# First attention: twelve sums of absolute weights in slots 9 to 22 in place of slots 6 to 22

## The edit

`share(j, n, 12)` hands out twelve items over n slots. Before, the sums stand in slots 6, 7, 9, 10, 12, 13, 15, 16, 18, 19, 21 and 22; after, in slots 9, 10, 11, 12, 14, 15, 16, 17, 19, 20, 21 and 22. The loads, the ring of three buffers and all other work of the slots keep their code.

```diff
     def vector(self, dve, slot, slots):
-        first, within = 5, 18
+        first, within = 8, 15
         for k in share(slot - first, within, len(self.halves)) if first <= slot < first + within else ():
 
             dve.wait_ge(self.loaded[k % self.RING], 16 * (k // self.RING + 1))
             dve.tensor_reduce(self.sums[:, k:k + 1], self.raw_of(k), AX.X, ALU.add,
                               apply_absolute_value=True).then_inc(self.summed, 1)
```

## What the kernel has to compute

```python
def _L0_attn_ref(x, Wq, bq, Wk, bk, Wv, bv, Wo, bo):
    q = (x @ Wq + bq).reshape(B, S, H, D)
    k = x @ Wk + bk
    v = x @ Wv + bv
    attn = jax.nn.softmax(jnp.einsum('bnhd,bmd->bnhm', q, k) * scale, axis=-1)
    return jnp.einsum('bnhm,bmd->bnhd', attn, v).reshape(B, S, H * D) @ Wo + bo

def ternary_quant(w):                      # layer 1; layer 2 is alike
    scale = jnp.mean(jnp.abs(w)) + EPS
    q = jnp.clip(jnp.round(w / scale), -1.0, 1.0) * scale
...
x = _layernorm(x + _L0_attn_ref(x, ...), axis=-1)
x = _layernorm(x + _L0_ffn_ref(x, ...), axis=-1)
```

## Baseline

| | us |
|---|---|
| time, median of 3 runs | 583.57 (583.22 to 584.82) |
| profiled execution, its own time | 583.46 |
| its span on the slowest core (core 7) | 581.7 |
| spans of the other cores | 576.4 to 579.6 |
| TensorE busy in the span | 480.6 (83%) |
| VectorE busy | 425.7 (73%) |
| ScalarE busy | 300.0 (52%) |
| GpSimd busy | 177.7 (31%) |

### Its profile

How to read it: one execution, slowest core, us unless ns; L and a number is a source line. 1 busy time by engine, 2 the same in 40 slices (tenths; PEclk the granted TensorE clock), 3 DMA queues, 4 the chain that set the end, 5 groups by cost and what they waited for, 6 DMA issues and landing times.

```text
span 581.7 us, 9259 instructions; the slowest of 8 cores (576.4 to 581.7 us)
## 1 busy us (share of the span) xinstructions
PE 480.6 (83%) x3426; PEld 411.3 (71%) x3426; DVE 425.7 (73%) x777; ACT 300.0 (52%) x541; POOL 177.7 (31%) x167
## 2 busy tenths in 40 slices
PE   2888999889999998797786759798597778998894
PEld 1787999789879986565585648686487644555793
DVE  3685988888548777999556978699856776764543
ACT  2473656456546846798558621020234367667531
POOL 0122121696303381544233259056003300000101
PEclk9898999989999997899878877899699799999997
DMA  8567431000001130221011111010000100200001
GB/s 214 179 186 242 112 87 44 11 19 11 19 0 54 51 101 0 65 100 64 1 60 60 48 53 28 0 56 27 1 24 24 55 15 14 83 1 0 1 1 38
DMA packets 12428, 31.23 MB, mean 54 GB/s; under 512 B 2400, under 2 KB 4832, under 8 KB 12000
## 3 DMA queue, kind: packets, MB, share of 16 engines
q1 hardware_dynamic: 10560, 25.27, 14.7%
q0 software_dynamic: 1536, 4.72, 2.3%
q10 hardware_dynamic: 288, 0.66, 0.4%
HBM read 27.75 MB, written 2.88 MB: 53 GB/s over the span
## 4 chain that ended last, share of the span: by engine, by line
PE 48%; DVE 28%; ACT 10%; issue 9%; DMA 2%; POOL 2%; DVEq 0%; POOLq 0%; ACTq 0%
PE banks L867 6%; DVE all_lut_buffers L581 4%; PE banks L2355 4%; PE banks L885 3%; PE banks L2386 3%; PE banks L2272 3%; PE banks L2333 3%; ACT a_probs L1553 3%; PE banks L1468 3%; PE banks L1852 2%; PE banks L1416 2%; PE banks L1440 2%; PE banks L1389 2%; PE banks L1875 2%; DVE a_q_pad L1634 2%
## 5 line engine op out<-in xcount | busy, mean ns | idle before, releaser
L602 POOL TENSOR_SCALAR all_lut_bit<-all_lut_buffers 128x384 uint8<-128x384 bf16 (+1 forms) x36 | 43.8, 1218 | 116.4 <-DVE all_lut_buffers L581 76.5
L559 ACT ACTIVATE all_lut_buffers<-all_lut_low_bit,all_lut,all_lut_steps 128x384 f32<-128x384 bf16 x96 | 66.4, 704 | 12.5 <-DVE all_lut_buffers L581 12.4
L727 POOL TENSOR_TENSOR all_rstd<-all_mean_var,all_eps 128x2 f32<-128x2 f32 x16 | 3.1, 194 | 186.0 <-DVE all_mean_var L717 181.1
L581 DVE COPY_PREDICATED all_lut_buffers<-all_lut_bit,all_lut_buffers 128x384 f32<-128x384 uint8 x84 | 58.6, 697 | 1.2
L1553 ACT ACTIVATE a_probs<-banks 128x1024 f32<-128x1024 f32 (+1 forms) x48 | 45.7, 955 | 16.0 <-PE banks L1440 12.6
L867 PE MATMUL banks<-all_xT,f_act 128*128 128x256 f32 x280 | 46.2, 297 | 2.4 <-DVE all_xT L777 2.4
L1636 DVE TENSOR_REDUCE a_q_pad<-banks 128x4 f32<-128x1024 f32 x32 | 38.5, 1220 | 12.9 <-PE banks L1416 12.7
L867 PE MATMUL banks<-all_xT,f_mul 128*128 128x256 f32 x280 | 44.7, 292 | 0.0
L885 PE MATMUL banks<-f_down,f_h 128*128 128x256 f32 (+2 forms) x184 | 31.7, 302 | 13.6 <-DVE f_h L939 13.6
L867 PEld LDWEIGHTS banks<-all_xT,f_act 128*128 128x128 f32 x280 | 39.4, 200 | 3.7 <-DVE all_xT L777 3.5
L1416 PE MATMUL banks<-a_kT,a_qT 128*128 128x512 f32 x96 | 35.9, 448 | 4.3 <-DVE a_q_pad L1634 3.9
(11 more groups left out here) (228 smaller groups left out, 1241.1 us busy)
## 6 DMA issues: line engine op xcount, KB each, us to landing
all_shared<-in_a_q SPq DMA_DIRECT2D x4, 512.0 KB, 11.3
a__26112_54<-in_a_out SPq DMA_DIRECT2D x3, 512.0 KB, 12.0
all_shared<-in_f_act SPq DMA_DIRECT2D x1, 1024.0 KB, 7.1
all_shared<-in_f_mul SPq DMA_DIRECT2D x1, 1024.0 KB, 10.3
all_shared<-in_f_down SPq DMA_DIRECT2D x1, 1024.0 KB, 13.7
a__26112_54<-in_f_act SPq DMA_DIRECT2D x2, 512.0 KB, 7.2
a__26112_54<-in_f_mul SPq DMA_DIRECT2D x2, 512.0 KB, 6.7
a__26112_54<-in_f_down SPq DMA_DIRECT2D x2, 512.0 KB, 4.6
```

Of the source, the lines that this page charges most:

```text
L559: self.nc.scalar.activation(self.leaf(c, v), self.low_bit[:, c % 2], ACT.Identity, scale=self.steps[:, v:v + 1], bias=self.lut[:, 2 * v:2 ...
L581: dve.copy_predicated(to, self.bit[:, c % 2, 3 - bit], of).then_inc(self.merged, 1)
L602: pool.tensor_scalar(to, of, self.THRESHOLDS[k], None, ALU.is_ge).then_inc(self.compared, 1)
```

## On the chip

Run time stayed within half a per cent, down by 0.39%.

The changed kernel takes 583.48 us (median of 42 runs), the kernel before 585.6 us (42 runs). The ratio is 0.9961, with a 95% interval of 0.9950 to 0.9972: 0.0039 x 585.6 = 2.3 us faster (1.6 to 2.9 us). The prediction was a gain of 3.5 us and a time of 580.1 us (577.8 to 583.0 us). It had started from the three runs of before that were known then, 583.57 us, which lie 2.0 us under the median of the 42.

What follows compares the result with a forecast made beforehand. It took TensorE to bound the first attention from about 51 us on, after a pause caused by the late first sum. 583.57 - 3.8 (pause, slow matmuls) + 0.3 (short waits) = 580.1 us, range 577.8 to 583.0 us.

Steps and rivals of the forecast that it cites:

- The pause gone, with its slow matmuls: At the first sum in slot 6: the change removes TensorE's 2.60 us pause and 1.19 us of slow matmuls, 3.8 us.
- short waits: Slots 9 to 22: 0.3 us allowed for short waits of TensorE, as VectorE just fits the added sums.
- 1.19 us of slow matmuls: Twelve matmuls of L2386 behind the pause: 2.76 us there against 1.57 us eight microseconds later, counted as gain.
- VectorE just has room for two more sums, four in a row: Slots 9 to 22: two added sums take 2.4 us of VectorE, which has some 3 us free in 40.
- the repeated pauses that could have made the change slower: Groups of four sums: VectorE falls behind, TensorE pauses, clock falls, 2.0 us three times, 585.8 us; over 0.3% slower: 0.06.
- The ring of buffers is refilled in time: Loads of the halves: three slots less a sum leave 7.5 us for a load that took 6.71 us when crowded.
- All of it on the chain that ends last: First attention: the whole 3.8 us removed lies on the chain that ends last, so it shortens the kernel's time.
- The absolute time: Whole kernel: 583.57 - 3.8 + 0.3 = 580.1 us, with 8 chances in 10 for 577.8 to 583.0 us.

## Afterwards

### Why the prediction was right about the wait and too high in its gain

**The main cause.** The changed kernel is 2.3 us faster (ratio 0.9961, 0.9950 to 0.9972) because the first sum of absolute weights no longer makes VectorE wait for its load. In the kernel before that wait (3.89 us in the traced core) held up the division of the next head, and TensorE stood still 2.60 us for it. With the sums in their old slots, but the first two reading data that were on the chip already, the wait was gone and the mark came as early as with the change: the scaling step, the first new work behind the sums, started at 96.74 us, against 96.69 us changed and 99.45 us before (means of the eight cores). With the closer packing alone the time did not move (ratio 1.0009, 0.9991 to 1.0028).

**The pause gone, with its slow matmuls, 3.8 us less 0.3 us for short waits: nearly right, partly by luck.** At the scaling step the first pair of profiles gives 2.76 us. The prediction had read its 1.19 us of slow matmuls from one core, the only one of eight in that execution whose clock fell behind this pause, at 51 us. In a second profile of the kernel before it fell on five cores, and the waits were longer (up to 5.97 us). Counted to the scaling step from VectorE's last subtraction for the splitting of the weights (at about 40 us, ahead of all sums), the two profiles of before take 59.13 and 60.69 us, the changed kernel 56.38 and 56.37 us: 3.5 us on the mean of both pairs, which is the predicted sum. The term is a matter of chance for one core, and one core of one trace does not size it.

**VectorE just has room for two more sums, four in a row: right.** The packing costs 0.2 us (56.38 us from that subtraction to the scaling step, against 56.20 us with the sums in their old slots and no wait). TensorE stayed busy throughout the stretches from 58 to 70 and from 80 to 90 us of the traced core, where VectorE was busy for 11.65 of 12 and 8.87 of 10 us; the repeated pauses that could have made the change slower did not come.

**The ring of buffers is refilled in time: right.** In the changed kernel no sum waits for a load, on any core of two profiles.

**"All of it on the chain that ends last": the step that failed.** Of the 2.76 us gained up to the scaling step, 1.6 us is given back before the first attention ends (1.15 us is left at its second residual sum). The give-back lies near 126 us, at a pause of TensorE of 2.0 us in which VectorE is held up by a merge of another layer's weights. In three profiles of kernels that keep the wait for the first half, the granted clock fell behind this pause on 3 of 24 cores; in three profiles of kernels without that wait it fell on 22 of 24. Where it fell, the stretch from the scaling step to the second residual sum took 75.3 to 76.7 us, elsewhere 74.2 to 74.3 us. With the wait in place the clock did fall on 12 of the 24 cores some 8 us earlier, behind another pause, of 1.9 us, and there it cost nothing: the merge then started later but ended no later (2.78 us on one core, in place of 4.37 us), and the 2.0-us pause shrank to 0.4 us. With 18 extra matmuls ahead of TensorE's next work at the 2.0-us pause the clock fell on no core; that run did not give the time back, as the extra matmuls ended 1.6 us too late, and the stretch came out 1.5 us longer at full clock. So the place of the fall is what costs, which the counting shows; why a kernel that is 2.76 us earlier draws it to that pause was not settled.

The Trainium skill, page "TensorE: Matmul & The Clock Gate", part on the HAM clock gate, has the array's clock set by how busy it has been of late. The traces agree: the fall went away where the pause was filled. The same part calls the number of slow matmuls at a kernel's start "run-variable". In the middle of this kernel the traces show the like: in two profiles of the kernel before, the fall stood behind the pause at 51 us on one core and on five.

**The absolute time: the base was low.** 580.1 us was 583.57 us less 3.5 us; the median of 42 runs of the kernel before is 585.6 us. From that base the same sum gives 582.1 us. So 2.0 us of the 3.4 us by which the time was missed is the scatter of the three runs it started from. The other 1.4 us to 583.48 us is of the size of the give-back.

**What stays open.** At the second residual sum the two pairs of profiles differ by 1.85 us on the mean of the cores, counted from VectorE's last splitting subtraction (134.30 us before, 132.45 us changed), in line with the measured 2.3 us (1.6 to 2.9 us). The measured time is that of the slowest core, though, and not a mean. Behind this sum the cores of one profile spread over several microseconds, and how much is won or lost there was not taken apart.

### What to carry to other kernels

A wait that an in-order engine meets for work that is not urgent costs what it holds up on the critical engine; ask of each such step whether its data have landed by its turn, and move it behind that. A gain early in a long chain moves everything behind it in time: look for the next pause of the matrix engine, and count only what gets past it. Size a term from all cores of the trace, not from the slowest one, and take the base time with its scatter: here three runs lay 2 us under the median of 42.

### What the runs showed of the hardware that was not expected

A fall of TensorE's clock costs by where it comes: 1.1 to 2.4 us behind the 2-us pause near 126 us (25 cores), nothing some 8 us earlier (12 cores). A pause of 2.00 us was followed by a fall on a core of the changed kernel, and one of 3.40 us by none on a core of the kernel before.

The 2-us pause itself comes from one instruction, the merge. On core 0 of the changed kernel VectorE's timeline has a single predicated copy of 128x384 at 4.36 us; three such copies take 1.84 us at 128.24 us, where GpSimd has no operation:

```profile
120.07 4.36 DVE L581 COPY_PREDICATED all_lut_buffers<-all_lut_bit,all_lut_buffers 128x384 f32<-128x384 uint8 x1
...
128.24 1.84 DVE L581 COPY_PREDICATED all_lut_buffers<-all_lut_bit,all_lut_buffers 128x384 f32<-128x384 uint8 x3
```

GpSimd's timeline on that core has two of its own operations just there, and the copy ends 0.45 us behind the second:

```profile
119.27 2.38 POOL L1028 TENSOR_TENSOR fold_two<-fold_one 128x1024 f32<-128x1024 f32 x1
121.62 2.36 POOL L1029 TENSOR_TENSOR fold_two<-fold_one 128x1024 f32<-128x1024 f32 x1
```

The Trainium skill, page "SBUF — State Buffer", section on the two separate sides, says that a VectorE operation with two inputs in SBUF and a GpSimd operation that reads SBUF share a pair of ports as an exclusive lock, held for the whole instruction. The trace agrees: 4.36 us beside GpSimd's work, 0.6 us a copy without it. On core 1 of the kernel before the copy started 1.6 us later beside the same two operations, took 2.78 us, and again ended 0.46 us behind the second.

A load of 512 KB issued within 4 us of 3 MB of other loads ahead of it took 16.98 us from its issue to its use; the first one in the kernel before, whose 3 MB had been issued some 9 us ahead of it, took 6.71 us.
